# Half of the attention's query-spreading transfers issued by ScalarE instead of SyncE

## The chip, the cores and the metric

The kernel runs on one core of a Trainium2 chip. The metric is the device time in microseconds of one execution. A core has TensorE (PE in the profile), VectorE (DVE), ScalarE (ACT), GpSimd (POOL) and SyncE (SP), each with its own stream of instructions, and 16 DMA engines that move what the streams issue.

## The reference, cut to what matters

```python
x = x + 0.5 * ffn(layernorm(x))          # mixture of 4 experts, top 2, 256 -> 512 -> 256
x = x + attn(layernorm(x))
x = x + 0.5 * ffn(layernorm(x))

def attn(x):                             # x: (2, 2048, 256), 16 heads of 16
    Q, K, V = heads(x @ Wq.T + bq), heads(x @ Wk.T + bk), heads(x @ Wv.T + bv)
    Z = einsum('bhsp,bhsn->bhspn', V, K)
    Y = einsum('bhtn,bhtpn->bhtp', Q, cumsum(Z, axis=2))
    return merge(Y) @ Wo.T + bo
```

Attention is linear: a running sum of key-value products for each head, read out by the queries. Both batches have 2048 tokens, so there are 4096 tokens in all.

## The kernel before, in words

The 4096 tokens are 32 chunks of 128 tokens (NT = 32), eight blocks of four chunks (TB = 4). The program has three parts, written out for each engine by hand: `mixture(0)`, `attention()`, `mixture(1)`. Engines meet only through semaphores; each engine works through its own stream in order. Parts of the two mixtures are laid into the attention: the last tokens of the first mixture are summed there (gathers by GpSimd, sums by ScalarE and VectorE), and the routing of the second one is started (line 585 turns its rows by DMA on SyncE's queue in chunks 9 to 20).

In attention a chunk c has these steps. `scores(c, m)` (line 2204, TensorE) multiplies the chunk's keys with its queries for the two halves m of the heads. To do eight heads in one product the queries stand in a block pattern `qx`: head j of a half has its 16 rows in block j, and zeros elsewhere. `expand(c)` (line 573, SyncE) fills it: eight transfers of 16 KB, one for each j, each issued by its own instruction (line 579), from `qp`, which holds the query's high and low parts for a block of four chunks. `qx` has two buffers, for even and odd chunks, so `expand(c)` waits until the scores of chunk c - 2 are done, and for `a_qp`, the query parts of its block. The scores wait for `a_qx`, which counts the landed transfers (NX = 16 x 8 for a chunk). VectorE masks the scores (line 1459), ScalarE makes their high parts (line 1815), GpSimd the low parts (line 805), TensorE multiplies them with the values (`outputs`, line 2222), ScalarE copies the output (`y_copy`, line 1825), TensorE turns it (`y_T`, line 2265), ScalarE copies the turned output (`yT_copy`, line 1831), TensorE projects it (line 2276), VectorE adds it to x (line 1466).

The loop is skewed: in iteration c, TensorE does the scores of chunk c + 1, turns and projects the output of chunk c - 1, and computes the outputs of chunk c; SyncE spreads the queries of chunk c + 2. ScalarE's iteration c (line 1842) begins with `yT_copy(c - 1)`. Then come, by t = c mod 4, steps that prepare the next block n + 1: in t = 0 the copy `hT_high` of its turned rows (line 1769), read by VectorE's line 1395, and later the key copy in line 1788; in t = 1 the query copies (lines 1788, 1795), after which VectorE makes the low parts of the queries (line 1434) and raises `a_qp`; in t = 2 `ktok_high` (line 1805), for which TensorE's `values` waits; in t = 3 the normalized rows of the block after (line 1759) and `value_high` (line 1810), read by VectorE's line 1454, for which TensorE's `keys_values` waits. Between them stand the two score copies (line 1815), then `y_copy(c)`, then the first sum of a mixture token (line 1612) and, in the middle chunks, the rows of the second mixture (lines 1561, 1568).

SyncE's stream in attention is `expand(1)`, and then for each c `expand(c + 2)` and the row transposes of iteration c (`turn_row`, line 582), which wait for VectorE's line 875. In the mixtures SyncE loads and stores expert rows; ScalarE issues DMAs only at the program's start (lines 1548 to 1553).

Of the kernel before, what the change touches and what calls it, by code (L numbers as in the profile page):

```python
# [14 lines left out]
P = 128  # L15
# [15 lines left out]
def macaron_kernel(nc, x, Wq, bq, Wk, bk, Wv, bv, Wo, bo, router_w, rn_g, rn_b, w1, ln_g, ln_b, w2, on_g, on_b, out):  # L31
    NB, T, D = x.shape
    E, _, H = w1.shape
    NT = NB * T // P
    KC = D // P
    HC = H // P
    TB = 4
    BT = TB * P
    NBLK = NT // TB
    HD = 16  # L40
    HPC = P // HD
# [23 lines left out]
    with ExitStack() as ctx:  # L65
# [3 lines left out]
        def sem(name):  # L69
            return ctx.enter_context(nc.semaphore(name))  # L70
# [26 lines left out]
        def at_kb(kb, shape, dt=F32):  # L97
            n = 1
            for k in shape:
                n *= k  # L100
            words = n if dt == F32 else n // 2
            assert 256 * kb + words <= 101 * 256
            v = area[:, int(256 * kb):int(256 * kb) + words]
            v = v if dt == F32 else v.bitcast(dt)
            names = "abcdef"[:len(shape)]
            if len(shape) == 1:
                return v
            return v.rearrange(f"p ({' '.join(names)}) -> p {' '.join(names)}", **dict(zip(names, shape)))
# [49 lines left out]
        qx = at_kb(40, [2, HPC, KC, 2, P], F16)  # L158
# [4 lines left out]
        qp = at_kb(68, [KC, 2, BT], F16)  # L163
# [154 lines left out]
        a_qx = [sem(f"a_q_expanded{b}") for b in range(2)]  # L318
# [8 lines left out]
        def wait(eng, s, value):  # L327
            if value > 0:
                eng.wait_ge(s, value)
# [36 lines left out]
        def stores(n, r):  # L366
            return 16 * sum(S % 2 < halves(S // 2) for S in range(r, n, R_Y))
# [78 lines left out]
        def octet_in(c, d):  # L446
            return GO * 2 + LOGITS_IN.index(c - d) if c - d in LOGITS_IN else None

        def rows_taken(c):
            return [2 * GT + u for u in range(GT) if ROW_IN[u] == c]  # L450

        def leaving(c):
            return GT + c if 0 <= c < GT else None
# [9 lines left out]
        def _(sp):  # L463
# [109 lines left out]
            def expand(c):  # L573
                wait(sp, a_qp, c // TB + 1)
                wait(sp, a_s, KC * (c - 1))
                cols = slice(c % TB * P, (c % TB + 1) * P)
                for j in range(HPC):
                    rows = slice(j * HD, (j + 1) * HD)
                    sp.dma_start(qx[rows, c % 2, j], qp[rows, :, :, cols]).then_inc(a_qx[c % 2], 16)  # L579

# [966 lines left out]
        def _(act):  # L1547
# [29 lines left out]
            def exps(O):  # L1577
                ts = slice(O % GO * TO, (O % GO + 1) * TO)
                act.wait_ge(r_lgd, O + 1)
                act.activation(ex[:, ts], lgd[:, :, :], ACT.Exp).then_inc(r_ex, 1)  # L1580
# [25 lines left out]
            def first_weighted(i):  # L1606
                r, G = i % R_C, i // GT
                act.wait_ge(g_y[r], 32 * (i // R_C + 1))
                act.wait_ge(r_gate, G + 1)
                wait(act, c_x, i - R_C + 1)  # L1610
                yA, yB, acc = out_of(i)
                act.activation(acc[:, r], yA[:, r], ACT.Copy,
                               scale=gate[:, G % 2, 0, i % GT:i % GT + 1]).then_inc(c_ya, 1)
# [140 lines left out]
            def h_rows(n, tiles):  # L1754
                if tiles[0] == 0:
                    wait(act, s_rs, n + 1)
                    wait(act, s_T, KC * n)
                for t in tiles:
                    last = act.activation(h[:, t, :], X[:, n * TB + t, :], ACT.Identity,
                                          bias=onr[:, t:t + 1], scale=ors[:, t:t + 1])  # L1760
                if tiles[-1] == TB - 1:
                    last.then_inc(s_h, 1)

            def hT_high(n):
                for c in range(KC):
                    wait(act, s_T, KC * n + (c + 1))
                    if c == 0:
                        wait(act, a_v, 2 * n)
                    act.activation(hTh[:, c, :], bank[6 + c][:, :], ACT.Copy).then_inc(s_hTh, 1)
# [10 lines left out]
            def qk_copy(n, k, dst):  # L1780
                if k == 1:
                    wait(act, a_vl, n)
                for c in range(KC):
                    wait(act, a_qk, 4 * n + (2 * (1 - k) + c + 1))
                    src = bank[6 + c][:, :]
                    if k == 0:
                        src = src.rearrange("p (a t) -> p a t", t=CH).unsqueeze(2).to_broadcast([P, 2 * TB, 2, CH])
                    act.activation(dst[c], src, ACT.Identity, bias=bqk[:, k, c:c + 1], scale=aev).then_inc(a_qf, 1)
# [10 lines left out]
            def key_high(n):  # L1799
                wait(act, a_qf, 4 * n + 2)  # L1800
                act.activation(kp[:, n % 2, :, 0], kf, ACT.Copy).then_inc(a_kh, 1)

            def ktok_high(n):
                wait(act, a_kt, 2 * n + 1)
                act.activation(ktok[:, n % 2, 0].rearrange("p t d -> p (t d)"), bank[6][:, :].bitcast(F16),
                               ACT.Copy).then_inc(a_kth, 1)

            def value_high(n):
                wait(act, a_vf, 2 * n + 2)
                act.activation(vtok[:, n % 2, 0], vf, ACT.Copy).then_inc(a_vh, 1)  # L1810

            def score_high(c, m):
                wait(act, a_sm, KC * c + (m + 1))
                wait(act, a_y, c - 1)
                act.activation(shl[:, c % 2, 0, m], sm[:, m], ACT.Copy).then_inc(a_sh, 1)  # L1815


            def y_copy(c):
                wait(act, a_y, c + 1)
                wait(act, a_yt, c)  # L1820
                y = banks[:, 3:5, 0:D].rearrange("p a (x r d) -> p a x r d", r=2, d=HD)
                ys = ysb_a.rearrange("p a (x d) -> p a x d", d=HD)
                for r in range(2):
                    rows = slice(r * CH, (r + 1) * CH)
                    last = act.activation(ys[rows], y[rows, :, :, r], ACT.Copy, scale=iys[rows])
                last.then_inc(a_ysb, 1)

            def yT_copy(c):
                wait(act, a_yt, c + 1)
                wait(act, a_wo, c)  # L1830
                act.activation(yT.rearrange("p r (a t) -> p r a t", a=2),
                               bank[4][:, 0:D].rearrange("p (a r t) -> p r a t", a=2, r=2), ACT.Copy).then_inc(a_ytc, 1)

            def attention():
                value_high(0)
                act.wait_ge(c_x, GT)
                act.wait_ge(b_var, 2 * NP)
                for r in range(R_Y):
                    act.wait_ge(st_y[r], stores(2 * NP, r))
                for m in range(KC):  # L1840
                    score_high(0, m)
                for c in range(NT):
                    n, t = c // TB, c % TB
                    next_block = n + 1 < NBLK
                    if c > 0:
                        yT_copy(c - 1)
                    if t == 0 and next_block:
                        hT_high(n + 1)
                    if t == 3 and n + 2 < NBLK:
                        h_rows(n + 2, range(2, TB))  # L1850
                    if t == 3 and next_block:
                        value_high(n + 1)
                    if c + 1 < NT:
                        for m in range(KC):
                            score_high(c + 1, m)
                    if t == 1 and next_block:
                        qk_copy(n + 1, 0, qf[(n + 1) % 2])
                    if t == 2 and next_block:
                        ktok_high(n + 1)
                    y_copy(c)  # L1860
                    if leaving(c - 1) is not None:
                        first_weighted(leaving(c - 1))
                    for i in rows_taken(c):
                        row(i)
                    if octet_in(c, 0) is not None:
                        exps(octet_in(c, 0))
                    if t == 0 and next_block:
                        qk_copy(n + 1, 1, [kf[:, c] for c in range(KC)])
                        key_high(n + 1)
                    if t == 1 and next_block:  # L1870
                        query_high(n + 1)
                    if t == 2 and n + 2 < NBLK:
                        h_rows(n + 2, range(0, 2))
                yT_copy(NT - 1)

            mixture(0)
            attention()
            mixture(1)

# [468 lines left out]
```

## Time and profile before

| what | value |
|---|---|
| median of 3 runs | 1024.23 us (1018.48 to 1025.08) |
| the profiled execution | 1021.81 us, its span 1020.1 us |
| busy in the span | PE 811.4 us (80%), DVE 732.3 (72%), POOL 563.5 (55%), ACT 488.8 (48%) |
| TensorE's granted clock, mean | 0.926 |
| line 579 | 256 issues, 385.8 to 680.4 us: the attention stage |

The span runs from the first to the last instruction of the profiled execution. Busy time counts arithmetic instructions, not the issuing of DMAs; an issue has a duration of its own on the queue of its engine (SPq, ACTq). Start times are from the span's start. "Idle before" names in brackets what ended an engine's wait.

### The profile page before, as it was taken

The numbers are of one execution on the slowest core, as the hardware profiler recorded it, in microseconds if no ns is written. First come the engines' busy times: TensorE is split into PE (matmuls) and PEld (weight loads), VectorE is DVE, ScalarE is ACT, GpSimd is POOL, SyncE is SP. The second block draws the span as 40 slices with busy tenths as digits, with TensorE's granted clock in tenths as the row PEclk, the third lists the DMA queues.
The fourth block names the chain that finished last, engine by engine and source line by source line (L and its number), as shares of the span: only waits on it lengthen the run. The fifth ranks groups of instructions, "written<-read, shape, count | busy, mean of one in ns | idle before, by whom it ended". The sixth has DMA issues, their size and how long they took to land.

```text
span 1020.1 us, 26403 instructions
## 1 busy us (share of the span) xinstructions
PE 811.4 (80%) x8444; PEld 625.3 (61%) x8444; DVE 732.3 (72%) x2193; ACT 488.8 (48%) x938; POOL 563.5 (55%) x632
## 2 busy tenths in 40 slices
PE   2472599999898997888889898887998998999600
PEld 1461478778776785655556555555787886888500
DVE  5588866778777765589789857766677775888255
ACT  4724466333434364656767664534763332444211
POOL 4472325572556463787787467763345714555274
PEclk9995599999999999999999989988999998999855
DMA  9063644664665511112222122325445647664443
GB/s 330 40 213 100 181 110 139 157 198 115 142 155 148 134 53 40 48 39 51 52 55 52 36 55 71 127 74 136 103 136 158 199 118 151 158 163 137 132 142 108
DMA packets 181497, 121.31 MB, mean 119 GB/s; under 512 B 119669, under 2 KB 171129, under 8 KB 180857
## 3 DMA queue, kind: packets, MB, share of 16 engines
q1 hardware_dynamic: 168098, 85.00, 31.8%
q0 software_dynamic: 12288, 33.57, 10.7%
q8 instruction: 77, 1.26, 0.5%
q10 hardware_dynamic: 984, 1.07, 0.3%
q14 instruction: 50, 0.41, 0.1%
HBM read 49.32 MB, written 45.61 MB: 93 GB/s over the span
## 4 chain that ended last, share of the span: by engine, by line
PE 43%; DVE 20%; issue 14%; POOL 11%; ACT 5%; DMA 3%; SPq 3%; DVEq 0%; ACTq 0%; POOLq 0%
PE banks L2069 4%; PE banks L2052 4%; PE banks L2070 4%; PE banks L2054 4%; PE banks L2071 4%; PE banks L2053 4%; POOL slots_in L670 3%; PE banks L2161 3%; POOL area L758 3%; SPq L579 2%; POOL stds L678 2%; PE banks L2163 2%; PE banks L2162 2%; PE banks L2276 2%; PE banks L2028 2%
## 5 line engine op out<-in xcount | busy, mean ns | idle before, releaser
L678 POOL TENSOR_TENSOR stds<-vare,expo 128x4 f32<-128x4 f32 x76 | 80.8, 1063 | 207.4 <-DVE vare L1037 207.1
L2052 PE MATMUL banks<-area,w1h 128*128 128x256 f16 (+1 forms) x608 | 160.8, 269 | 6.9 <-ACT area L1586 5.8
L2053 PE MATMUL banks<-area,w1h 128*128 128x256 f16 (+1 forms) x608 | 160.8, 269 | 0.0
L2054 PE MATMUL banks<-area,w1l 128*128 128x256 f16 (+1 forms) x608 | 160.8, 269 | 0.0
L2069 PE MATMUL banks<-w2all,area 128*128 x560 | 153.4, 274 | 3.9 <-DVE area L1051 3.7
L2070 PE MATMUL banks<-w2all,area 128*128 x560 | 153.3, 274 | 0.0
L2071 PE MATMUL banks<-w2all,area 128*128 x560 | 152.9, 273 | 0.0
L1051 DVE SCALAR_TENSOR_TENSOR area<-banks,area 128x512 f16<-128x512 f32 (+1 forms) x152 | 98.1, 645 | 67.4 <-ACT area L1593 66.9
L1593 ACT ACTIVATE area<-banks 128x512 f16<-128x512 f32 (+1 forms) x152 | 84.7, 557 | 112.3 <-PE banks L2054 111.4
L670 POOL DMA_INDIRECT slots_in<-area,spos x96 | 101.9, 1061 | 39.9 <-issue 26.8
L805 POOL TENSOR_TENSOR area<-area 128x512 f16<-128x512 f32 x64 | 80.7, 1272 | 77.5 <-ACT area L1815 77.3
L694 POOL DMA_INDIRECT area<-slots_out,pos x96 | 96.9, 1010 | 25.4 <-issue 21.3
L1603 ACT ACTIVATE area<-banks,stds 128x256 f32<-128x256 f32 x140 | 65.7, 469 | 75.7 <-PE banks L2071 68.8
L2161 PE MATMUL banks<-area 64*128 64x32 f16 (+1 forms) x766 | 73.7, 223 | 31.5 <-DVE area L1454 11.3
L2028 PE MATMUL banks<-gramh,area 128*128 x280 | 69.0, 282 | 17.3 <-DVE var L1032 8.4
L2161 PEld LDWEIGHTS banks<-area 64*128 64x128 f16 (+1 forms) x766 | 39.1, 95 | 61.7 <-issue 25.5
L1815 ACT ACTIVATE area<-area 128x512 f16<-128x512 f32 x64 | 40.1, 628 | 69.4 <-DVE area L1459 68.9
L2163 PE MATMUL banks<-area 64*128 64x32 f16 (+1 forms) x766 | 73.3, 219 | 0.0
L2162 PE MATMUL banks<-area 64*128 64x32 f16 (+1 forms) x766 | 72.5, 219 | 0.0
L2052 PEld LDWEIGHTS banks<-area,w1h 128*128 x608 | 60.7, 100 | 16.1 <-issue 8.8
L2029 PE MATMUL banks<-graml,area 128*128 x280 | 68.9, 282 | 0.0
L1032 DVE CUSTOM_DVE_ANT_0 area<-banks,area 128x256 f16<-128x256 f32 x140 | 54.1, 421 | 19.6 <-PE banks L2029 17.9
(306 smaller groups left out, 2198.0 us busy)
## 6 DMA issues: line engine op xcount, KB each, us to landing
slots_out<-area SPq DMA_DIRECT2D x140, 128.0 KB, 2.0
area<-slots_in SPq DMA_DIRECT2D x64, 256.0 KB
X<-in_L_attn_x_dram SPq DMA_DIRECT2D x8, 512.0 KB, 8.3
slots_in<-zrow SPq DMA_DIRECT2D x16, 256.0 KB, 3.6
area<-area SPq DMA_DIRECT2D x256, 16.0 KB
out_dram<-X SPq DMA_DIRECT2D x32, 128.0 KB, 2.6
area<-slots_in SPq DMA_TRANSPOSE x140
area<-in_L_ffn_w_dram SPq DMA_DIRECT2D x4, 512.0 KB, 11.3
```

What stands on the lines that cost most here:

```text
L670: pool.indirect_dma_start(slots_in[G % 2], bass.IndirectOffsetOnAxis(spos[:, O % 2, k, j:j + 1], 0), rows_of(i).rearrange("p c d -> p (c d ...
L678: pool.tensor_tensor(stds[:, p % R_SD], vare[:, p % 2].unsqueeze(2).to_broadcast([P, 2, 2]), expo[:, :].unsqueeze(1).to_broadcast([P, 2, 2 ...
L694: pool.indirect_dma_start(d[:, i % R_C], None, slots_out[G % 2], bass.IndirectOffsetOnAxis(pos[:, G % 2, k, t:t + 1], 0)).then_inc(g_y[i % ...
L1051: dve.scalar_tensor_tensor(out=part_of(p, Rl[:, p % 2, ms]), in0=part_of(p, hidden(k)), scalar=0.0, in1=part_of(p, Rh[:, p % 2, ms]), op0= ...
L2052: pe.matmul(o, w1h[c][m][:, bass.ds(e, 1), :], a[:, c], start=(c == 0), stop=False)
L2053: pe.matmul(o, w1h[c][m][:, bass.ds(e, 1), :], a[:, KC + c], start=False, stop=False)
L2054: last = pe.matmul(o, w1l[c][m][:, bass.ds(e, 1), :], a[:, c], start=False, stop=(c == KC - 1))
L2069: pe.matmul(o, Rh[:, p % 2, k, rows], w2h[k][:, bass.ds(e, 1), :], start=(k == 0), stop=False)
L2070: pe.matmul(o, Rh[:, p % 2, k, rows], w2l[k][:, bass.ds(e, 1), :], start=False, stop=False)
L2071: last = pe.matmul(o, Rl[:, p % 2, k, rows], w2h[k][:, bass.ds(e, 1), :], start=False, stop=(k == HC - 1))
L2161: pe.matmul(o, lh, rh, start=start, stop=False, **kw)
L2163: return pe.matmul(o, ll, rh, start=False, stop=stop, **kw)
```

## The change

Chunks 0 and 1 are spread as before. From chunk 2 on SyncE issues the transfers of heads j = 0 to 3 of each half, and ScalarE those of j = 4 to 7, right after the copy of the turned output of the chunk before (line 1831), with the same two waits. The counts on `a_qx` and the data moved stay.

```diff
@@ SyncE, expand(c) @@
-                for j in range(HPC):
+                for j in range(HPC if c < 2 else HPC // 2):
                     rows = slice(j * HD, (j + 1) * HD)
                     sp.dma_start(qx[rows, c % 2, j], qp[rows, :, :, cols]).then_inc(a_qx[c % 2], 16)
@@ ScalarE, attention() @@
                     if c > 0:
                         yT_copy(c - 1)
+                    if c + 2 < NT:
+                        expand_rest(c + 2)
                     if t == 0 and next_block:
                         hT_high(n + 1)
...
+            def expand_rest(c):
+                act.wait_ge(a_qp, c // TB + 1)
+                act.wait_ge(a_s, KC * (c - 1))
+                cols = slice(c % TB * P, (c % TB + 1) * P)
+                for j in range(HPC // 2, HPC):
+                    rows = slice(j * HD, (j + 1) * HD)
+                    act.dma_start(qx[rows, c % 2, j], qp[rows, :, :, cols]).then_inc(a_qx[c % 2], 16)
```

## Rows read from the trace of the kernel before

**Rows 1.** The page's chain that ended last, shares by engine

```profile
PE 43%; DVE 20%; issue 14%; POOL 11%; ACT 5%; DMA 3%; SPq 3%; DVEq 0%; ACTq 0%; POOLq 0%
```

**Rows 2.** Attention's stretch: us, PE, PEld, DVE, ACT, POOL busy, clock, DMA share, GB/s

```profile
395.00:690.00 295.00, 256.61 (x3235) 164.65 (x3230) 224.52 (x509) 174.43 (x305) 214.03 (x237) 0.96 0.23 59
```

**Rows 3.** Chain of waits, 482 to 494 us: start, us, what

```profile
482.13 1.24 SPq L585
...
483.48 0.61 SPq L579
...
484.13 0.59 SPq L579
...
486.04 1.13 SPq L579
...
488.49 1.75 DMA area<-area
```

**Rows 4.** Waits, 395 to 690 us: who, for whom, total us, times, longest

```profile
ACT area L1815 <- DVE area L1459: 68.9, 42, 5.7
...
PEld banks L2161 <- DMA area<-area: 9.1, 9, 2.3
```

**Rows 5.** Line 579: ns least, median, most; first and last start

```profile
L579 SPq DMA_DIRECT2D area<-area x256: 585/595/1734, 385.8 to 680.4; - x128
```

**Rows 6.** Timeline of ScalarE and SyncE, the first microseconds: start, us, what

```profile
0.79 0.55 ACTq L1548 DMA_DIRECT2D rw<-in_L_ffn_router_w_dram  x1
...
3.56 0.52 ACTq L1553 DMA_DIRECT2D area<-in_L_ffn_ln_g_dram  x1
4.11 1.28 ACT L1561 ACT_TABLE_LOAD   x1 [4.11 <-issue]
...
0.79 2.11 SPq L465 DMA_DIRECT2D X<-in_L_attn_x_dram  x4
```

**Rows 7.** Timeline of ScalarE and VectorE, chunk 4 (t = 0)

```profile
434.64 0.38 ACT L1831 ACTIVATE area<-banks 128x256 f32<-128x256 f32 x1 [2.35 <-PE banks L2265]
434.92 1.08 ACT L1769 ACTIVATE hTh<-banks 128x512 f16<-128x512 f32 x2
...
435.84 1.28 DVE L1395 TENSOR_TENSOR hTl<-banks,hTh 128x512 f16<-128x512 f32 x2
```

**Rows 8.** Timeline of ScalarE, chunk 5 (t = 1)

```profile
446.90 0.63 ACT L1815 ACTIVATE area<-area 128x512 f16<-128x512 f32 x1 [3.02 <-DVE area L1459]
```

**Rows 9.** Timeline of ScalarE, SyncE and TensorE, chunk 6 (t = 2)

```profile
457.03 0.63 ACT L1815 ACTIVATE area<-area 128x512 f16<-128x512 f32 x1 [2.92 <-DVE area L1459]
457.96 0.63 ACT L1815 ACTIVATE area<-area 128x512 f16<-128x512 f32 x1 [0.30 <-DVE area L1459]
458.50 1.01 ACT L1805 ACTIVATE area<-banks 128x1024 f16<-128x1024 f16 x1
...
456.42 10.62 SPq L579 DMA_DIRECT2D area<-area  x16
...
459.56 0.28 PE L2161 MATMUL banks<-wTh,hTh 128*128 128x256 f16 x1 [0.74 <-ACT area L1805]
...
463.26 0.41 PE L2161 MATMUL banks<-area 128*64 128x512 f16 x2 [0.91 <-issue]
```

**Rows 10.** Timeline of ScalarE and VectorE, chunk 7 (t = 3)

```profile
464.51 0.38 ACT L1831 ACTIVATE area<-banks 128x256 f32<-128x256 f32 x1 [2.65 <-PE banks L2265]
...
465.78 1.04 ACT L1810 ACTIVATE area<-area 128x1024 f16<-128x1024 f32 x1
...
467.67 1.99 DVE L1454 TENSOR_TENSOR area<-area 128x1024 f16<-128x1024 f32 x1
```

**Rows 11.** Timeline of ScalarE and VectorE, chunks 19 and 27

```profile
582.76 1.05 ACT L1810 ACTIVATE area<-area 128x1024 f16<-128x1024 f32 x1
...
587.30 1.22 DVE L1454 TENSOR_TENSOR area<-area 128x1024 f16<-128x1024 f32 x1
...
667.57 1.06 ACT L1810 ACTIVATE area<-area 128x1024 f16<-128x1024 f32 x1 [3.11 <-DVE area L1447]
```

## The prediction

> **What bounds the kernel now.** I read the page's chain of waits first. TensorE holds 43% of the path that sets the end, VectorE 20%, SyncE's queue and the transfers only 3% each, ScalarE 5% [rows 1]. The change lives in the attention stage, so I took that stage's busy times next: in 295 us, some 31 chunks, TensorE is busy 257 us, VectorE 225, GpSimd 214, ScalarE 174, and the DMA engines are 23% used [rows 2]. No engine fills the stage; it is a loop of waits of about 9.5 us a chunk. ScalarE has about 120 us free in it, so the question is not whether 120 more issues fit but whether they stand where ScalarE is idle.
>
> What can SyncE's eight issues cost today? The chain between 482 and 489 us shows it: SyncE waits for a row, issues its transpose (1.24 us), then eight issues, and 1.75 us after the last of them began its data has landed [rows 3]. In all, TensorE waits 9.1 us in 9 places for these transfers [rows 4]. That is small: elsewhere the queries land well ahead of the scores.
>
> **What one issue costs on either engine.** On SyncE an issue of this line takes 595 ns at the median and 1734 at most [rows 5]; the starts in rows 3 give a pitch of 0.65 (483.48 to 484.13), and over seven steps with one long issue among them 0.72 (483.48 to 488.49); I take 0.64. ScalarE issues DMAs only at the start: 0.55 us and 0.52 us for the first and the last of six, the first beside SyncE's four, which take 2.11 us together (0.53 each), and its first other instruction begins 0.03 us after its last issue ends, though nothing else held it [rows 6]. So I read two things: both engines can issue side by side, and on ScalarE what stands behind an issue waits for it.
>
> One page of the Trainium skill speaks against the change here: "Perfetto Trace Analysis", section "DMA Instruction — HWDGE (DVE, Sync)", says that descriptor generation is one block, locked for one sequencer at a time, and that lock time is part of an issue's profiled length. By that rule simultaneous issues would lengthen each other. Rows 6 do not show it for the first three issues (0.53 to 0.55 us beside each other); what it would do here is rival 2.
>
> **The change, part by part.** Chunks 0 and 1 keep eight issues on SyncE. For chunks 2 to 31, 4 x 30 = 120 issues leave SyncE and stand on ScalarE, behind the copy of the transposed output (line 1831) of an iteration and ahead of everything else in it, with two waits. The wait for the scores of the chunk before last never comes last: TensorE does those scores an iteration before the transpose that line 1831 waits for. The wait for the query parts holds only where a new block of four begins. Behind a held ScalarE stand the two score copies, and behind these the output copy (line 1825), for which TensorE waits. Ends of the cost: all 120 exposed is 120 x 0.64 = 77 us; none exposed is 0, with SyncE's gain on top.
>
> Four issues take 4 x 0.64 = 2.56 us, so the next instruction on ScalarE begins 2.6 us after line 1831's start. I go through the four kinds of iteration (chunk mod 4).
>
> *Kind 0* (chunks 4, 8, 12, 16, 20, 24). Line 1831 starts at 434.64 and the copy of the next block's rows (line 1769) at 434.92, so it moves by 2.6 - 0.28 = 2.3 us. VectorE's line 1395 needs it and starts at 435.84, only some 0.35 us after the first of the two copies ends (434.92 and half of 1.08) [rows 7]. Net 2.0 us, and VectorE behind it works on without a gap into the next iteration, so this is a stretch of the path: 6 x 2.0 = 12. Chunk 0 has the same four issues ahead of line 1769 with more slack; I take 1. Together 13.
>
> *Kind 1* (seven). ScalarE stands idle 3.02 us for VectorE's mask before its next instruction [rows 8]; 2.6 us of issues fit in. 0.
>
> *Kind 2* (chunks 2, 6, ..., 26: seven). The query parts come ready late: SyncE's issues begin at 456.42, and ScalarE's can begin no sooner. They end at 459.0; the score copy stood at 457.03 and moves by 2.0. The pair of copies then runs without its gap of 0.30, so the key copy (line 1805) moves from 458.50 to 460.1, by 1.6. TensorE waits for exactly that copy at 459.56 [rows 9]. 7 x 1.6 = 11.2. A part of this is given back below: the scores at 463.26 began 0.91 us late.
>
> *Kind 3* (chunks 3, 7, ..., 23, and 27). Line 1831 starts at 464.51, two row copies follow it, and the value copy (line 1810) stands at 465.78; all move by 2.3. VectorE's line 1454 needs the last (end 466.82) and starts at 467.67, so slack is 0.85 to 0.95 and 1.35 comes through [rows 10]. In chunk 19 the copy ends at 583.81 and its reader starts at 587.30, and in chunk 27 it waits 3.11 us anyway [rows 11]: both free. 5 x 1.35 = 6.8.
>
> *Long issues.* Some of SyncE's issues take 1.1 us and more (1.13 at 486.04 in rows 3). If one in fifteen of ScalarE's 120 does, 8 x 0.6 = 5 us, of which under half falls in exposed places: 2.
>
> *SyncE.* Its half ends 4 x 0.64 = 2.56 us sooner. All waits for these transfers are under 2.4 us, so those from chunk 2 on go: about 7 of the 9.1 us, the rest belonging to chunk 1, which stays. Where a block of four begins the scores wait up to 0.91 us more, booked as issue; that gives some 2 to 3. Next late is the loop over ScalarE and VectorE. I take 9 us off; the ends are 0 and 12. ScalarE's own half is not late: issued at an iteration's start, landed some 3.7 us later (the last issue begins at 1.9 and lands 1.75 after that, as in rows 3), and needed one iteration on. Rows turned by SyncE start when VectorE has them ready, so moving them gains no more than this.
>
> Sum: 13 + 11.2 + 6.8 + 2 - 9 = 24 us. Mixtures on either side have no such transfers and keep their time. The profiled execution took 1021.8 us, so 1045.8; the median of the three runs is 2.4 us above it, within their spread (1018.5 to 1025.1), so I leave it there: 1046.
>
> **The rivals.**
>
> 1. *ScalarE's issues cost it nothing.* If ScalarE's sequencer reached the issues ahead of time and let them run beside its arithmetic, only SyncE's gain is left: 1021.8 - 9 = 1013, or 1018 with half of it. For it: ScalarE is busy only 174 of 295 us. Against it: rows 6, where the instruction behind the issues waits for them, and line 1831 itself waits up to 2.65 us for TensorE in kinds 0 and 3, so nothing behind it can start early. It decides if the copies of lines 1769 and 1810 stand as near to line 1831 as today. This is the side of no loss; it would need to give 10 us to be told from no change.
>
> 2. *The two engines hold each other up.* Each issue waits for the other's, so in the seven places of kind 2, where both are released at one moment, four issues take up to eight pitches, 5.1 us: 7 x 2.56 = 18 more, and SyncE's half there is no sooner than today, so 3 us of the gain stay away: 1046 + 21 = 1067. For it speaks the rule named above; against it, rows 6.
>
> 3. *Half of the delay falls into waits that stand elsewhere.* ScalarE waits 68.9 us in 42 places for VectorE's mask [rows 4], and TensorE and GpSimd have gaps too. If a delay of kind 0 meets VectorE's delay of kind 3 rather than adding to it, 31 becomes some 17, and the sum 17 + 2 - 9 = 10: 1032. Against it: VectorE has no gap behind line 1395 in the rows of kind 0.
>
> **How the numbers follow.** The forecast has 0.58, rival 1 has 0.13, rival 2 0.12, rival 3 0.17. The range from 1018 to 1068 takes in the rivals up to the half of rival 1; the likeliest case alone is 1037 to 1056 (gain 0 to 12, kinds 2 and 3 one third off). A measurement of this kernel tells about 1% from no change, 10 us: under 1014 only the better end of rival 1, 0.05; from 1014 to 1034 the rest of it, rival 3's larger part and a tail of the forecast, 0.25; above, 0.70.
>
> **What would show each step.** In the changed profile, kind 0 must show four issues on ScalarE's queue between lines 1831 and 1769, the latter some 2.6 us behind the former, and VectorE waiting for it; kind 1 no change; kind 2 the key copy 1.6 us later and TensorE waiting for it; kind 3 the value copy late and line 1454 waiting. TensorE's 9.1 us for the transfers should be nearly gone. The stage should be 20 to 28 us longer, all else equal. If issues of kind 2 on either engine take over 0.9 us each, it is rival 2. If ScalarE's copies follow line 1831 as closely as today, I am wrong at the root; if they are late but nobody waits for them, it is rival 3.

## The result, and the profile after

The changed kernel takes 1059.5 us (median of 3 runs, 1057.74 to 1060.05) where the one before takes 1024.23: a ratio of 1.0354, 95% interval 1.0307 to 1.0402. It is slower by 35 us by the medians and by 36 by the ratio and by the spans of the profiled executions (1056.0 us against 1020.1); 24 were forecast. The forecast of 1046 is 13.5 us below the measured time, and rival 2's 1067 is only 7.5 us above it, so the number alone does not decide between them; the rows and the runs below do. Nearly all of the difference lies in the attention: line 1831's first copy starts 1.9 us later than before, its last one 36.5 us later.

The page's chain that ended last, of the changed kernel (answers to rows 1):

```profile
PE 44%; DVE 15%; issue 12%; POOL 11%; ACT 7%; ACTq 5%; DMA 3%; SPq 1%; DVEq 0%; POOLq 0%
ACTq L1884 5%; PE banks L2171 4%; PE banks L2079 4%; PE banks L2062 3%; PE banks L2064 3%; PE banks L2063 3%; PE banks L2080 3%; PE banks L2081 3%; POOL slots_in L670 3%; PE banks L2173 3%; PE banks L2172 3%; POOL area L758 3%; POOL stds L678 2%; PE banks L2038 2%; PE banks L2039 2%
```

ScalarE's queue, which was not on the path at all, now holds 5% of it, with line 1884, the new issues, as its costliest line. SyncE's queue went from 3% to 1%.

Busy times of the attention's stretch (us, PE, PEld, DVE, ACT, POOL, granted clock, DMA share, GB/s; answers to rows 2):

```profile
395.00:726.00 331.00, 272.90 (x3292) 171.11 (x3288) 228.28 (x510) 174.25 (x307) 214.34 (x239) 0.91 0.20 52
```

The stretch grew from 295 to 331 us. VectorE, ScalarE and GpSimd are about as busy as before; TensorE is 16 us busier, and its mean granted clock is 0.91 and not 0.96. The clock has two levels (1.2 and 2.4 GHz), so the share of time at the lower one is twice what the mean lacks: 2 x 0.04 x 295 = 24 us before and 2 x 0.09 x 331 = 60 us after. The forecast has no term for that.

The pages' rows of busy time over the whole span, before and after, split the 36 us as TensorE sees them:

```profile
PE 811.4 (80%) x8444; PEld 625.3 (61%) x8444; DVE 732.3 (72%) x2193; ACT 488.8 (48%) x938; POOL 563.5 (55%) x632
```

```profile
PE 828.4 (78%) x8444; PEld 632.2 (60%) x8444; DVE 734.5 (70%) x2193; ACT 486.9 (46%) x938; POOL 560.3 (53%) x632
```

The same 8444 matmuls take 17.0 us longer, and TensorE's idle time grew from 1020.1 - 811.4 = 208.7 to 1056.0 - 828.4 = 227.6 us, by 18.9. The rows of its matmuls' waits from 395 us to the end of the stage (who, for whom, total us, times, longest) show where the idle time comes from, before and after:

```profile
PE banks L2161 <- DVE area L1454: 11.3, 7, 2.9
PE banks L2161 <- DVE area L1475: 7.5, 7, 1.4
PE banks L2161 <- DMA area<-area: 6.3, 7, 1.8
PE banks L2161 <- ACT area L1805: 1.5, 2, 0.7
```

```profile
PE banks L2171 <- DVE area L1475: 18.2, 10, 4.8
PE banks L2171 <- DVE area L1454: 14.1, 7, 3.0
PE banks L2171 <- ACT area L1805: 10.5, 4, 3.4
PE banks L2171 <- DMA area<-area: 2.4, 2, 1.9
```

Line 1475 is a mask that VectorE makes behind line 1395 (kind 0): 10.7 us more; with the issues in kind 0 alone its row stands at 17.6. The key copy, line 1805 (kind 2), makes 9.0 more, line 1454 (kind 3) 2.8 more, the transfers 3.9 less; together 18.6.

**Kind 0** (t = 0, chunk 4; answers to rows 7). Timeline of ScalarE, VectorE and TensorE:

```profile
440.97 0.38 ACT L1831 ACTIVATE area<-banks 128x256 f32<-128x256 f32 x1 [1.61 <-PE banks L2275]
441.03 2.55 ACTq L1884 DMA_DIRECT2D area<-area  x4
443.68 1.08 ACT L1769 ACTIVATE hTh<-banks 128x512 f16<-128x512 f32 x2 [2.33 <-issue]
...
444.31 1.29 DVE L1395 TENSOR_TENSOR hTl<-banks,hTh 128x512 f16<-128x512 f32 x2 [1.29 <-ACT hTh L1769]
...
446.91 0.23 PE L2171 MATMUL banks<-area 64*128 64x128 f16 x1 [1.91 <-DVE area L1475]
...
448.20 0.63 PE L2171 MATMUL banks<-hTh,wTh 128*128 128x512 f16 x1
```

The four issues stand where the forecast put them, and line 1769 follows line 1831 by 2.71 us (it was 0.28). VectorE now waits for it (in the whole stage 13.1 us in six places; 13 was forecast for kind 0), TensorE waits 1.91 us for VectorE, and about 1 us after the wait its matmuls of this shape begin to take 0.63 us; in the kernel before, the same one of this chunk took 0.38:

```profile
439.60 0.38 PE L2161 MATMUL banks<-hTh,wTh 128*128 128x512 f16 x1
```

The stretch from 447.80 to 451.10 us has a granted clock of 0.50, the lower level (the columns are those of rows 2):

```profile
447.80:451.10 3.30, 3.30 (x9) 1.19 (x8) 3.27 (x4) 1.51 (x3) 3.30 (x3) 0.50 0.00 0
```

In the kernel before, TensorE has no such wait at this place, and the granted clock from 438.90 to 443.00 us is 1.00. That is what the missing term looks like: TensorE stood idle, and its work behind the wait ran at the lower level.

**Kind 1** (chunk 5; rows 8) cost nothing that can be told, as forecast (its run alone is below). One issue even begins beside the arithmetic ahead of line 1831, whose wait was already met:

```profile
452.65 1.06 ACT L1801 ACTIVATE area<-area 128x1024 f16<-128x1024 f32 x1
453.05 0.59 ACTq L1884 DMA_DIRECT2D area<-area  x1
453.61 0.37 ACT L1831 ACTIVATE area<-banks 128x256 f32<-128x256 f32 x1
453.96 2.13 ACTq L1884 DMA_DIRECT2D area<-area  x3
456.20 1.15 ACT L1815 ACTIVATE area<-area 128x512 f16<-128x512 f32 x2 [2.22 <-DVE area L1459]
```

The issues did not quite fit into the wait: VectorE's first mask was ready at 455.33, and the score copy starts at 456.20, 0.11 us after the last issue.

**Kind 2** (chunk 6, and the issues of chunk 22; answers to rows 9). ScalarE's and TensorE's timeline:

```profile
464.91 2.86 ACTq L1884 DMA_DIRECT2D area<-area  x4
467.87 1.15 ACT L1815 ACTIVATE area<-area 128x512 f16<-128x512 f32 x2 [5.00 <-PE banks L2173]
468.93 1.00 ACT L1805 ACTIVATE area<-banks 128x1024 f16<-128x1024 f16 x1
...
469.99 0.28 PE L2171 MATMUL banks<-wTh,hTh 128*128 128x256 f16 x1 [2.50 <-ACT area L1805]
...
641.56 4.42 ACTq L1884 DMA_DIRECT2D area<-area  x4
```

TensorE's wait for the key copy grew from 0.74 to 2.50 us, 1.76 where 1.6 was forecast. It does so in four of the seven places only ("10.5, 4" above); in chunk 10, for one, TensorE comes to it late itself. The four issues took 2.53 to 4.42 us in the seven places, 3.1 in the mean.

**Kind 3** (chunk 7; answers to rows 10). ScalarE and VectorE:

```profile
474.02 2.53 ACTq L1884 DMA_DIRECT2D area<-area  x4
476.60 1.09 ACT L1759 ACTIVATE h<-X,xf 128x256 f32<-128x256 f32 x2 [2.26 <-issue]
477.61 1.04 ACT L1810 ACTIVATE area<-area 128x1024 f16<-128x1024 f32 x1
...
478.68 1.22 DVE L1454 TENSOR_TENSOR area<-area 128x1024 f16<-128x1024 f32 x1 [1.47 <-ACT area L1810]
```

VectorE waits 1.47 us for the value copy; 1.35 was forecast. But line 1454 itself takes 1.22 us here, and 1.99 in the kernel before (rows 10), so TensorE's wait for it grows by 0.8 us only, before and after:

```profile
469.72 0.23 PE L2161 MATMUL banks<-area 64*128 64x128 f16 x1 [1.18 <-DVE area L1454]
```

```profile
479.96 0.23 PE L2171 MATMUL banks<-area 64*128 64x128 f16 x1 [1.97 <-DVE area L1454]
```

In each of the five places that the forecast counted it grows by 0.8. What made line 1454 longer before stays open.

TensorE's weight loads wait for the transfers (rows 4) 2.9 us in two places, where they waited 9.1 in nine; its matmuls, in the rows above, 2.4 us where they waited 6.3:

```profile
PEld banks L2171 <- DMA area<-area: 2.9, 2, 2.1
```

### The profile page after: what moved, and what is told of

It reads as the page before. It is cut to its first block, busy times and chain, and to the rows that moved or that the text cites. A ratio compares the mean times of both kernels' runs of the same rounds, so it can differ in the third digit from the quotient of the medians.

```text
span 1056.0 us, 26433 instructions
## 1 busy us (share of the span) xinstructions
PE 828.4 (78%) x8444; PEld 632.2 (60%) x8444; DVE 734.5 (70%) x2193; ACT 486.9 (46%) x938; POOL 560.3 (53%) x632
## 4 chain that ended last, share of the span: by engine, by line
PE 44%; DVE 15%; issue 12%; POOL 11%; ACT 7%; ACTq 5%; DMA 3%; SPq 1%; DVEq 0%; POOLq 0%
ACTq L1884 5%; PE banks L2171 4%; PE banks L2079 4%; PE banks L2062 3%; PE banks L2064 3%; PE banks L2063 3%; PE banks L2080 3%; PE banks L2081 3%; POOL slots_in L670 3%; PE banks L2173 3%; PE banks L2172 3%; POOL area L758 3%; POOL stds L678 2%; PE banks L2038 2%; PE banks L2039 2%
## 5 line engine op out<-in xcount | busy, mean ns | idle before, releaser
L2171 PE MATMUL banks<-area 64*128 64x32 f16 (+1 forms) x766 | 75.6, 227 | 37.7 <-DVE area L1475 18.2
L2173 PE MATMUL banks<-area 64*128 64x32 f16 (+1 forms) x766 | 74.4, 221 | 0.0
L2172 PE MATMUL banks<-area 64*128 64x32 f16 (+1 forms) x766 | 74.1, 222 | 0.0
L1032 DVE CUSTOM_DVE_ANT_0 area<-banks,area 128x256 f16<-128x256 f32 x140 | 54.1, 420 | 19.3 <-PE banks L2039 17.6
```

Source lines behind the costliest of these rows:

```text
L2171: pe.matmul(o, lh, rh, start=start, stop=False, **kw)
L2172: pe.matmul(o, lh, rl, start=False, stop=False, **kw)
L2173: return pe.matmul(o, ll, rh, start=False, stop=stop, **kw)
```

## The experiments

Each ratio is against the kernel before, run beside it on the same chip; intervals in brackets are 95%. The diffs are cut. Those of the runs of single kinds, of SyncE's part, of the issues behind the preparation and of the change without kind 2 are against the changed kernel, those of the copies on ScalarE and of the later row turns against the kernel before.

**One kind alone, four runs.** In the diff K is 0, 1, 2 or 3; in the other iterations SyncE issues all eight.

```diff
-                for j in range(HPC if c < 2 else HPC // 2):
+                for j in range(HPC if c < 2 or c % TB != (K + 2) % 4 else HPC // 2):
...
-                    if c + 2 < NT:
+                    if c + 2 < NT and t == K:
                         expand_rest(c + 2)
```

> ScalarE issues its four only in iterations with t = 0; in the others SyncE issues all eight. Theory (what stands behind the issues on ScalarE waits, and here that is the copy of the turned rows, which the whole block waits for; TensorE's clock falls in the new waits): 16 to 19 us slower than before, half of what the change costs, in the seven iterations of this kind alone. Rival A (the two queues hold each other up): SyncE has long issued its part here, so under 8 us. Rival B (the delays of the kinds stand for one another, so that each alone costs nearly the whole): over 25 us.

Measured: 1039.49 us against 1022.73, ratio 1.0130 (1.0083 to 1.0176): 13 us by the ratio and 17 by the medians, at the lower end of the theory's 16 to 19. Rivals A and B fall. One premise of rival A does not hold: in chunk 4 SyncE's issues begin at 438.54, beside ScalarE's four (437.77 to 440.31), which take 2.54 us all the same.

> ScalarE issues its four only in iterations with t = 1. Theory: they stand in ScalarE's wait of some 3 us for VectorE's mask, so the time is that of before, or up to 4 us less by SyncE's shorter part. Rival A (an issue on ScalarE costs by itself, wherever it stands, by queue or descriptor work): a quarter of the change's cost, 9 us slower.

Measured: 1026.0 against 1022.73, ratio 1.0024 (0.9993 to 1.0055): no change that can be told, and not the 9 us of an issue that costs wherever it stands.

> ScalarE issues its four only in iterations with t = 2, where it must first wait for the query parts. Theory: 10 to 16 us slower than before (the score copies and the key copy are late by up to 2 us in seven places, less what the scores no longer wait for, plus TensorE at half clock). Rival A (the two queues hold each other up, and only here both start at one moment): over 20 us, with issues of over 0.9 us on either queue. Rival C (the delay is paid back by the queries that land sooner): within 4 us of before.

Measured: 1034.2 against 1022.73, ratio 1.0093 (1.0055 to 1.0131): 9.5 us by the ratio, 11.5 by the medians. Rival C falls. Rival A in its strong form falls too, but the issues are not quite those of kind 0. The new line's issues, ns least, median and most, with kind 0 alone and then with kind 2 alone:

```profile
L1884 ACTq DMA_DIRECT2D area<-area x32: 592/618/1034, 400.6 to 697.1; - x32
```

```profile
L1884 ACTq DMA_DIRECT2D area<-area x28: 596/652/1734, 420.0 to 673.2; - x28
```

With both engines released at one moment the median rises by 5%, not twofold; it is the longest that are longer.

> ScalarE issues its four only in iterations with t = 3, ahead of the row copies and the value copy. Theory: 4 to 8 us slower than before (1.35 us in five places, and some clock). Rival B (the kinds stand for one another): over 12 us. The four runs of single kinds together should come to the change's 36 us within 6 if the delays add.

Measured: 1031.32 against 1022.73, ratio 1.0069 (1.0034 to 1.0104): 7 us by the ratio, 8.6 by the medians. Rival B falls. Together the four ratios give 1.3 + 0.24 + 0.93 + 0.69 = 3.2%, the change 3.5%: within the intervals the delays add.

**SyncE's shorter part by itself.**

```diff
+        def landed(k):
+            return NX * (k + 1) // 2 if k > 0 else 0
...
-                    wait(dve, a_qx[b], NX * 2 * n)
+                    wait(dve, a_qx[b], landed(2 * n))
...
-                    wait(act, a_qx[b], NX * 2 * n)
+                    wait(act, a_qx[b], landed(2 * n))
...
-                    if c + 2 < NT:
-                        expand_rest(c + 2)
...
-                    wait(pe, a_qx[c % 2], NX * (c // 2 + 1))
+                    wait(pe, a_qx[c % 2], landed(c // 2 + 1))
```

> SyncE issues its four transfers from chunk 2 on and nobody issues the other four (those blocks of the queries keep what chunks 0 and 1 left; the counts of landed transfers are set to match). Forecast's term for SyncE's shorter part: 9 us faster than before, 0 to 12. Rival: TensorE was hardly ever late by these transfers alone, so under 3 us.

Measured: 1017.47 against 1021.98, ratio 0.9963 (0.9926 to 1.0000): 4 us, between the two, with an interval from 0 to 8; the term of 9 was about twice too large. Since this kernel leaves half of the transfers out, it also moves fewer bytes, so 4 us is the most that the shorter part gives by itself, as far as this run can tell.

**ScalarE's time without its transfers**, with four copies and then with six. `spare` is a new scratch tile, `s_busy` a new semaphore.

```diff
...
+                    if c + 2 < NT:
+                        busy(c + 2)
...
+            def busy(c):
+                act.wait_ge(a_qp, c // TB + 1)
+                act.wait_ge(a_s, KC * (c - 1))
+                for k in range(4):
+                    act.activation(spare[:, :], wTh[:, 0, 0, :], ACT.Copy).then_inc(s_busy, 1)
+                    act.wait_ge(s_busy, 4 * (c - 2) + k + 1)
```

> SyncE issues all eight as before, ScalarE issues nothing, but at the place of its issues it makes four small copies, each waited for, behind the same two waits: about 2.5 us of ScalarE's time with no transfer in it. Theory (only the time in which what stands behind waits): 30 to 45 us slower than before, as the change or more, since SyncE's part is not shorter. Rival A (queues, descriptor work, or transfers of two engines in each other's way): under 15 us slower.

Measured: 1039.23 against 1021.98, ratio 1.0175 (1.0118 to 1.0232), 17 us: neither. The copies were shorter than meant. Kind 0 on ScalarE:

```profile
434.23 0.38 ACT L1833 ACTIVATE area<-banks 128x256 f32<-128x256 f32 x1 [1.61 <-PE banks L2276]
434.51 1.75 ACT L1884 ACTIVATE spare<-wTh 128x256 f16<-128x256 f16 x4
436.29 1.08 ACT L1771 ACTIVATE hTh<-banks 128x512 f16<-128x512 f32 x2
```

What stands behind them starts 2.06 us after line 1831's copy, not 2.71. So the same with six:

> As the run with four small copies in place of the issues, but with six, so that ScalarE is held for about 2.95 us (a copy stood 0.445 us behind the last) where the change's issues hold it for 2.65 and the four copies for 2.05. Theory (held time alone, with the clock that falls in the waits, makes the cost): more than twice the 17 us of the four copies, 36 to 50 us slower than before. Rival (the transfers themselves, or their queue, make half of the change's cost): in proportion to the held time, 22 to 27 us.

Measured: 1054.66 against 1025.07, ratio 1.0287 (1.0233 to 1.0341): 29 us, between the two expectations. What stands behind the six copies of kind 0 starts 2.96 us after line 1831's copy. Without one transfer on ScalarE, held time alone makes the larger part of the change's cost. The last 0.9 us of it cost 12 us, the first 2.06 cost 17: slack is used up first. The change holds ScalarE about as long (2.71 us in chunk 4; its four issues took 2.55 there and 2.95 in the mean over kinds 0, 2 and 3) and costs 36, and 40 without SyncE's gain. Some 10 us stay open between them, and the intervals, about 5 us each, nearly span that.

**TensorE kept at work in the new waits**, in the changed kernel and in the one before.

```diff
+            def filler(c):
+                wait(pe, a_sm, KC * (c + 1) + 1)
+                for k in range(14):
+                    pe.matmul(bank[0][:, 0:D], ident16[:, :], zrow[:, 0:D], start=True, stop=True)
...
                     outputs(c)
+                    if t in (0, 3) and c + 1 < NT:
+                        filler(c)
...
                     if t == 2 and n + 1 < NBLK:
+                        filler(c)
                         values(n + 1)
```

> The changed kernel with 14 idle matmuls of TensorE (128 columns by 256, into a bank whose scores are done) ahead of its waits in t = 0, 2 and 3, so that it does not stand idle there; some 1.6 us each. Theory of the clock (a third of the cost is TensorE at the lower of its two levels after the new waits): 6 to 12 us faster than the changed kernel, 1047 to 1053 us, with the stage's mean granted clock back at 0.95 or more. Rival: the clock costs nothing on the path: 1059 us or more, as the filling adds work.

> The kernel before with the same filling. Theory of the clock: little to win, since few stretches are at the lower level here: within 5 us of before. Rival (the filling by itself makes the stage faster or slower): off by more than 6 us, and then the run of the changed kernel with the filling must be read against this one.

Measured: the changed kernel with the filling 1044.08 against 1021.98, ratio 1.0220 (1.0165 to 1.0274); the kernel before with it 1026.41, ratio 1.0055 (1.0018 to 1.0092). Matmuls that compute nothing make the changed kernel 15 us faster by the medians and 14 by the ratios, more than was expected of them, while they cost the kernel before 4 by the medians and 6 by its ratio. The stretch's row and kind 0 on TensorE, with the filling:

```profile
395.00:717.00 322.00, 291.86 (x3534) 192.92 (x3532) 222.66 (x508) 172.69 (x304) 210.99 (x237) 0.96 0.20 53
```

```profile
441.77 1.70 PE L2275 MATMUL banks<-zrow,ident 128*128 128x256 f16 x14
443.75 0.23 PE L2171 MATMUL banks<-area 64*128 64x128 f16 x1 [0.28 <-DVE area L1475]
...
444.85 0.38 PE L2171 MATMUL banks<-hTh,wTh 128*128 128x512 f16 x1
```

The wait of 1.91 us is 0.28, the matmul behind it takes 0.38 again, and the mean clock is back at 0.96 (0.98 in the kernel before with the filling). VectorE's wait for line 1769 in this chunk is 1.29 us as without the filling: what is gone is the lower level, not the delay. So the lower level holds some 15 us of the change's 36, up to 20 if the filling costs there what it costs the kernel before; the intervals leave some 7 us either way. That the same matmuls took 17 us longer in the change fits.

**The issues behind the preparation.**

```diff
-                for j in range(HPC if c < 2 else HPC // 2):
+                for j in range(HPC if c < 2 or c % TB == 0 else HPC // 2):
...
-                    if c + 2 < NT:
-                        expand_rest(c + 2)
                     if t == 0 and next_block:
                         hT_high(n + 1)
...
                         value_high(n + 1)
+                    if c + 2 < NT and t != 2:
+                        expand_rest(c + 2)
```

> The changed kernel with ScalarE's issues moved behind the block's preparation: behind the copy of the turned rows in t = 0, behind the value copy in t = 3, as before in t = 1; in t = 2 SyncE issues all eight. 92 of the 120 issues stay on ScalarE. Theory (it matters what stands behind the issues, not how many there are): 0 to 8 us slower than before. Rival (the issues cost by their number): the three kinds' own 29 us slower.

Measured: 1030.11 against 1025.07, ratio 1.0024 (0.9989 to 1.0060). With 92 issues on ScalarE there is no loss that can be told, and at most 6 us by the interval; the same 92 ahead of the preparation cost 21 us (below). What they delay makes the cost, not their number.

**Row turns later on SyncE.**

```diff
-                    for i in rows_taken(c - 1):
+                    for i in rows_taken(c - 2):
                         turn_row(i)
```

> The kernel before, all eight issues on SyncE, nothing on ScalarE, but SyncE turns a row for the second mixture one chunk later, behind the next chunk's eight issues and not ahead of them. Theory (what SyncE's part can give back is little, 4 us with half of the issues gone): 0 to 6 us faster than before, within what can be told from no change. Rival: SyncE's row turns are what makes TensorE wait, and all of it comes back: 8 us or more faster.

Measured: 1028.4 against 1025.07, ratio 1.0023 (0.9993 to 1.0053). The weight loads' wait for the transfers falls from 9.1 us to this, from chunk 2 on neither they nor the matmuls wait for them any more, and the time does not fall:

```profile
PEld banks L2161 <- DMA area<-area: 2.0, 1, 2.0
```

In that execution TensorE waits 11.3 us for line 1475, where it waited 7.5.

**The change without kind 2.**

```diff
-                for j in range(HPC if c < 2 else HPC // 2):
+                for j in range(HPC if c < 2 or c % TB == 0 else HPC // 2):
...
-                    if c + 2 < NT:
+                    if c + 2 < NT and t != 2:
                         expand_rest(c + 2)
```

> The changed kernel, but in t = 2, where both engines start to issue at one moment, SyncE issues all eight. Theory (the kinds' delays add): the change's 36 us less the 11 us of that kind alone, 22 to 28 us slower than before. Rival A (the two queues in each other's way hold what the held time and the clock leave open, some 10 us, and that lies in t = 2): 12 to 18 us slower. Rival B (another kind takes the delay over): 31 us or more.

Measured: 1048.01 against 1026.64, ratio 1.0207 (1.0146 to 1.0267), 21 us: between the theory's 22 and rival A's 18, and the interval of 6 us either way holds both. Rival B falls. The three kinds alone gave 1.3 + 0.24 + 0.69 = 2.2%, so these three add. In the change kind 2 is worth 36 - 21 = 15 us, by itself 10; that some of what is open lies there is possible and not settled. No version that computes the whole result beats the kernel before.

## Why the prediction was right, and where it was not

- *Direction and mechanism: right.* What stands behind the issues waits for them. Line 1769 came 2.71 us behind line 1831 (2.6 forecast), kind 1 cost nothing that can be told, TensorE's wait for the key copy grew by 1.76 (1.6), VectorE's wait for the value copy came to 1.47 (1.35). ScalarE's time held without any transfer makes 29 of the 36 us, and the issues moved behind the preparation make no loss that can be told. Rival 1 falls with these rows, and with the run of kind 0 alone.
- *Rival 2* falls in the size it was given, though its 1067 is the nearer number: kind 2 alone costs 10 us and not some 26 (kind 2's 11 less some 3 of SyncE's gain, and 18), and issues beside each other take 5% more at the median. The Trainium skill's "Perfetto Trace Analysis", section "DMA Instruction — HWDGE (DVE, Sync)", has descriptor generation locked for one sequencer at a time; the medians of 0.618 and 0.652 us show that far less than a whole issue is waited for. Some of it there may be: in four of the seven places of kind 2 ScalarE's second issue begins within 0.02 us of one on SyncE's queue and takes 0.87 to 0.88 us, while SyncE's keeps 0.6; but the first issues, which begin as near to each other, both keep 0.6. What the longest issues wait for (1.73 us with kind 2 alone, 4.42 for four in chunk 22) stays open.
- *Rival 3* falls: the kinds alone add up to the whole, 3.2% against 3.5, within the intervals.
- *Step "SyncE", mis-sized:* 9 us off was forecast, 4 measured. The waits of 9.1 us did nearly vanish, but the row was that of the weight loads. The matmuls themselves waited 6.3 us for the same transfers, 1.6 of it in chunk 1, where nothing changes, so the bound was 4.7 and not 7, and the 2 to 3 us for the scores at the start of a block came on top without a row that shows them on the path. The run with later row turns removes the same waits and gains nothing that can be told; TensorE's wait for line 1475 is longer there. The Trainium skill, "DMA: Bandwidth & Descriptors", section "Issuing engines are not separate DMA queues", says that issuing from several engines saves only the sequencer's time; the runs agree, and here SyncE's time was worth 4 us at most and ScalarE's 40, with what TensorE's clock took.
- *Step "long issues", mis-sized:* 2 us were forecast. The four took 2.95 us in the mean in the 20 places of kinds 0, 2 and 3, not 2.56: 8 us more holding, 4.6 of it in chunks 19, 22 and 24 (3.90, 4.42 and 3.96). Five of the 120 issues took over 1 us, fewer than the eight assumed, but they were longer, and all five stand in these kinds.
- *A term left out:* TensorE's clock, some 15 us. The forecast moved every wait by a constant and left all matmuls their length. The waits that it forecast itself made TensorE stand idle, and part of the work behind them ran at the lower level.
- *The sizes of the kinds' delays* were too high for what they are without the clock: 13 + 11.2 + 6.8 + 2 = 33 against some 22 (the filled kernel's 22 us, less 4 for the filling, plus SyncE's 4). TensorE's rows of waits come to the same 22 and say where: 10.7 for 13 in kind 0; 9.0 for 11.2 in kind 2, where TensorE waits for the key copy in four places and not seven; 2.8 for 6.8 in kind 3. There the step from VectorE to TensorE failed: 1.35 us was to come through, and since line 1454 got shorter, 0.8 did.
- *Luck:* the forecast of 24 stands nearer to the measured 36 than its terms deserve. Delays and SyncE's gain were both too large, with opposite signs, and without the clock they come to some 18.

## What to carry to other kernels

An issue moved from a queue where little waits behind it to an engine that computes holds back, for its full length, what stands behind it there, and costs what is left once the slack of that instruction is used up. Look at that instruction and its readers first, down to the engine that sets the time, and only then at the engine's idle share. If issues must stand on such an engine, put them behind what others wait for: the same 92 issues cost 21 us ahead of the block's preparation and nothing that can be told behind it. And where a change adds waits for TensorE, add the time of the work behind them at the lower clock level.

## What the runs showed of the hardware that I had not expected

- A wait of 1.9 us on TensorE was followed by matmuls at the lower level (0.63 us for 0.38, at a granted clock of 0.50), and 14 empty matmuls in such waits brought the stretch's mean granted clock from 0.91 back to 0.96 and the time down by 15 us.
- ScalarE's queue can run ahead of its arithmetic: an issue began at 453.05, beside a copy that lasted from 452.65 to 453.71 and ahead of line 1831's copy, which stands before it in the program and started at 453.61. The transpose that this copy waits for had ended at 452.95.
- The same issue took 0.59 us at the least and 2.2 at the most on ScalarE. Four of ScalarE's five issues of over 1 us end within 0.01 us of a long one on SyncE's queue, as these two at 644.4:

```profile
642.20 2.21 ACTq L1884 DMA_DIRECT2D area<-area  x1
642.83 1.57 SPq L579 DMA_DIRECT2D area<-area  x1
```

So what holds them seems to hold both queues at once. It is not their meeting: in the kernel before, 17 of SyncE's 256 took over 1 us with none on ScalarE's queue. What it is, no row shows.
